# Adding layer 1's result to x1 inside the output tensor, by an accumulating DMA

### What is the reference?

```python
# layer 0: triangle product behind a group norm
x = x + _L0_conv_ref(_gn(x), ...)
# layer 1: spectral convolution with the lowest 12 x 12 modes
x = x + _L1_conv_ref(_gn(x), L1_conv_w_real, L1_conv_w_imag)
return x

def _L1_conv_ref(x, w_real, w_imag):
    x_ft = jnp.fft.fft2(xc, axes=(-2, -1))[:, :, :MODES, :MODES]
    out_ft = jnp.einsum('bcmn,comn->bomn', x_ft, w)
    ...
    return real(ifft2(out_full))
```

### What does the change do?

x1 is stored into the output tensor itself, and the scratch tensor is gone. Layer 1 doesn't load x1. Its result is copied from PSUM to SBUF, the even banks by VectorE and the odd ones by ScalarE, and GpSimd issues for each tile one DMA that adds the tile to the output in DRAM. The 5 SBUF tiles stay.

```diff
-        x1_v = x1_d.rearrange("h w c -> (h w c)").rearrange("(n g p f) -> n p g f", g=TG, p=P, f=WS * C)
+        x1_v = out.rearrange("a h w c -> (a h w c)").rearrange("(n g p f) -> n p g f", g=TG, p=P, f=WS * C)
...
         def _(sp):
...
-            for n in range(2):
-                sp.dma_start(by_group(xt[n]), x_v[n]).then_inc(loaded[n], DMA)
-            sp.wait_ge(z_ready, 1)
-            for n in range(2, XR):
-                sp.dma_start(by_group(xt[n]), x_v[n]).then_inc(loaded[n], DMA)
-            for n in range(NTG):
-                b = n % XR
-                sp.wait_ge(y_done, WS // 2 * n + WS // 2)
-                sp.dma_start(o_v[n], by_group(xt[b])).then_inc(stored[b], DMA)
-                if 1 <= n <= NTG - XR:
-                    b = (n - 1) % XR
-                    sp.wait_ge(stored[b], DMA * ((n - 1) // XR + 1))
-                    sp.dma_start(by_group(xt[b]), x_v[n - 1 + XR]).then_inc(loaded[b], DMA)
-            for b in range(XR):
-                sp.wait_ge(stored[b], DMA * len(range(b, NTG, XR)))
...
         def _(pool):
             pool.memset(spectrum[:, :, :], 0.0).then_inc(cleared, 1)
+            for n in range(NTG):
+                b = n % XR
+                pool.wait_ge(y_dve, WS // 4 * n + WS // 4)
+                pool.wait_ge(y_act, WS // 4 * n + WS // 4)
+                if n >= XR:
+                    pool.wait_ge(stored[b], DMA * (n // XR))
+                pool.dma_start(o_v[n], by_group(yo[b]), accum_op=ALU.add).then_inc(stored[b], DMA)
+            for b in range(XR):
+                pool.wait_ge(stored[b], DMA * len(range(b, NTG, XR)))
...
         def _(pe):
...
-                    if s % 2 == 0 and WS // 2 * n + s // 2 >= 8:
-                        pe.wait_ge(y_done, WS // 2 * n + s // 2 - 7)
+                    if s % 2 == 0 and n > 0:
+                        pe.wait_ge((y_dve, y_act)[s // 2 % 2], WS // 4 * (n - 1) + s // 4 + 1)
...
         def _(act):
...
+            for n in range(NTG):
+                if n >= XR:
+                    act.wait_ge(stored[n % XR], DMA * (n // XR))
+                for s in range(1, WS // 2, 2):
+                    act.wait_ge(y_ready, WS // 2 * n + s + 1)
+                    two = by_group(yo[n % XR])[:, :, 2 * C * s:2 * C * s + 2 * C]
+                    copy(two, ps[s].rearrange("p (g f) -> p g f", g=TG)).then_inc(y_act, 1)
...
         def _(dve):
...
             for n in range(NTG):
-                dve.wait_ge(loaded[n % XR], DMA * (n // XR) + DMA)
-                for s in range(WS // 2):
+                if n >= XR:
+                    dve.wait_ge(stored[n % XR], DMA * (n // XR))
+                for s in range(0, WS // 2, 2):
                     dve.wait_ge(y_ready, WS // 2 * n + s + 1)
-                    two = by_group(xt[n % XR])[:, :, 2 * C * s:2 * C * s + 2 * C]
-                    dve.tensor_tensor(two, ps[s].rearrange("p (g f) -> p g f", g=TG), two, ALU.add).then_inc(y_done, 1)
+                    two = by_group(yo[n % XR])[:, :, 2 * C * s:2 * C * s + 2 * C]
+                    dve.tensor_copy(two, ps[s].rearrange("p (g f) -> p g f", g=TG)).then_inc(y_dve, 1)
```

More of the change, by code:

```diff
@@ L864, in _, with finish_layer0 @@
             dve.tensor_tensor(low, mean, high, ALU.subtract).then_inc(scale_split, 1)
-def finish_layer0(nc, x, mixed_d, gate_d, scale_d, x1_d, fourier_d, keep):
+def finish_layer0(nc, x, mixed_d, gate_d, scale_d, out, fourier_d, keep):
     MR, XR = 4, 4
@@ L1116, in _, with layer1 @@
             link(dve.tensor_reduce(keep.sum_sq[:, :], row_sum[:, :], AX.X, ALU.add))
-def layer1(nc, fourier_d, x1_d, w_real, w_imag, inverse_rows, inverse_columns, out, keep):
+def layer1(nc, fourier_d, w_real, w_imag, inverse_rows, inverse_columns, out, keep):
     NM = MODES
@@ L1155, in layer1 @@
         span = TG * WS * C
-        xt = [t.sb(f"x{b}", [P, span]) for b in range(2)] + [early[:, span * b:span * b + span] for b in range(XR - 2)]
+        yo = [t.sb(f"yo{b}", [P, span]) for b in range(2)] + [early[:, span * b:span * b + span] for b in range(XR - 2)]
         ps = [t.ps(f"ps{k}", [P, L]) for k in range(8)]
@@ L1164, in layer1 @@
         inv_loaded = t.sem("inv_loaded")
-        loaded = [t.sem(f"loaded{b}") for b in range(XR)]
         stored = [t.sem(f"stored{b}") for b in range(XR)]
@@ L1183, in layer1 @@
         y_ready = t.sem("y_ready")
-        y_done = t.sem("y_done")
-        x_v = x1_d.rearrange("h w c -> (h w c)").rearrange("(n g p f) -> n p g f", g=TG, p=P, f=WS * C)
+        y_dve = t.sem("y_dve")
+        y_act = t.sem("y_act")
         o_v = out.rearrange("a h w c -> (a h w c)").rearrange("(n g p f) -> n p g f", g=TG, p=P, f=WS * C)
@@ L1351, in program @@
     gate_d = nc.dram_tensor("gate_d", [2, C, L, H], F32, kind="Internal").ap()
-    x1_d = nc.dram_tensor("x1_d", [L, L, C], F32, kind="Internal").ap()
     fourier_d = nc.dram_tensor("fourier_d", [GROUPS, M2, RG, C], F32, kind="Internal").ap()
@@ L1383, in program @@
             contract(nc, lr_d, mixed_d, scale_d, k)
-            finish_layer0(nc, x, mixed_d, gate_d, scale_d, x1_d, fourier_d, k)
-        layer1(nc, fourier_d, x1_d, ins["L1_conv_w_real"], ins["L1_conv_w_imag"], tab["t_inverse_rows"],
+            finish_layer0(nc, x, mixed_d, gate_d, scale_d, out, fourier_d, k)
+        layer1(nc, fourier_d, ins["L1_conv_w_real"], ins["L1_conv_w_imag"], tab["t_inverse_rows"],
                tab["t_inverse_columns"], out, k)
```

### Where does the old version spend its time?

The page is one execution under the profiler, slowest core; times in us unless marked ns, Lnnn a source line. Parts: engine busy times, 40 slices in busy tenths (PEclk is TensorE's granted clock), DMA queues, the critical chain, the costliest instruction groups (busy, mean ns, idle before and its releaser), DMA issues. The chain is left out here.

```text
span 3149.4 us, 41753 instructions
## 1 busy us (share of the span) xinstructions
PE 2514.5 (80%) x12694; PEld 1856.9 (59%) x12694; DVE 2261.2 (72%) x3681; ACT 1341.8 (43%) x1714; POOL 1327.1 (42%) x1106
## 2 busy tenths in 40 slices
PE   0006999999999979999899997398988898789776
PEld 0004666666666657777777776165655665488664
DVE  7887888888888758888888887576766676416444
ACT  0005888888888855555555554022212222100000
POOL 1007888888888613333333333144444444400000
PEclk9999999999999989999999999699999999859998
DMA  8756888888888666666666664699999999868999
GB/s 357 305 218 243 318 316 313 316 313 309 312 310 311 264 242 249 248 252 249 240 242 249 249 251 168 236 377 371 377 384 379 365 384 393 297 193 330 417 419 407
DMA packets 248407, 958.49 MB, mean 304 GB/s; under 512 B 31218, under 2 KB 31730, under 8 KB 245875
## 3 DMA queue, kind: packets, MB, share of 16 engines
q1 hardware_dynamic: 213936, 885.64, 74.2%
q10 hardware_dynamic: 34370, 71.54, 5.9%
HBM read 549.22 MB, written 407.90 MB: 304 GB/s over the span
## 5 line engine op out<-in xcount | busy, mean ns | idle before, releaser
L806 POOL TENSOR_TENSOR ct_total_sq<-ct_total_sq,ct_o_sq 128x2048 f32<-128x2048 f32 x64 | 306.2, 4784 | 527.0 <-ACT ct_o_sq L790 527.0
L756 PE MATMUL ct_acc_ps<-ct_l_hi,ct_r_hi 128*128 128x512 f32 x1024 | 412.5, 403 | 100.9 <-DVE ct_r_lo L825 80.3
L1072 POOL TENSOR_TENSOR fi_square_sum<-fi_square_sum,fi_square 128x1024 f32<-128x1024 f32 x128 | 302.6, 2364 | 424.5 <-ACT fi_square L1043 424.5
L631 DVE SCALAR_TENSOR_TENSOR pj_lr<-pj_v_ps,layer_b_val,pj_sig 128x1024 f32<-128x1024 f32 x256 | 328.7, 1284 | 166.7 <-ACT pj_sig L568 164.6
L819 DVE SCALAR_TENSOR_TENSOR ct_l_lo<-ct_l,layer_mask_sq,ct_l_hi 128x512 fp32r<-128x512 f32 x256 | 304.4, 1247 | 151.5 <-ACT ct_l_hi L770 151.5
L757 PE MATMUL ct_acc_ps<-ct_l_lo,ct_r_hi 128*128 128x512 f32 x1024 | 405.6, 396 | 0.0
L758 PE MATMUL ct_acc_ps<-ct_l_hi,ct_r_lo 128*128 128x512 f32 x1024 | 405.6, 396 | 0.0
L1043 ACT ACTIVATE fi_square<-fi_x 128x1024 f32<-128x1024 f32 x128 | 135.4, 1058 | 597.9 <-DVE fi_x L1100 588.3
L469 POOL TENSOR_TENSOR pj_x<-pj_x,layer_gn_shift 128x512 f32<-128x512 f32 x256 | 331.0, 1294 | 29.9 <-DVE pj_x L597 29.9
L999 PE MATMUL fi_y_ps<-fi_scaled,layer_w_bd 128*128 128x512 f32 x512 | 278.6, 627 | 71.6 <-DVE fi_scaled L1083 71.4
L1083 DVE TENSOR_TENSOR fi_scaled<-fi_m,fi_s_ps 128x512 f32<-128x512 f32 x256 | 174.3, 681 | 198.1 <-DMA fi_m<-mixed_d 191.7
(11 more groups left out here) (176 smaller groups left out, 4863.6 us busy)
## 6 DMA issues: line engine op xcount, KB each, us to landing
lr_d<-pj_lr SPq DMA_DIRECT2D x128, 1024.0 KB, 5.7
pr_x<-in_x SPq DMA_DIRECT2D x16, 4096.0 KB, 12.5
pj_x<-in_x SPq DMA_DIRECT2D x32, 2048.0 KB, 12.1
gate_d<-pj_gout SPq DMA_DIRECT2D x128, 512.0 KB, 6.7
ct_l<-lr_d SPq DMA_DIRECT2D x64, 1024.0 KB, 7.0
ct_r<-lr_d SPq DMA_DIRECT2D x64, 1024.0 KB, 9.0
mixed_d<-ct_o SPq DMA_DIRECT2D x64, 1024.0 KB, 4.9
fi_m<-mixed_d SPq DMA_DIRECT2D x128, 512.0 KB, 14.3
```

The source lines that it names most:

```text
L631: dve.scalar_tensor_tensor(out=out[:, :, RG * (m % 2):RG * (m % 2) + RG], in0=v_ps[:, :].rearrange("p (q i) -> p q i", i=RG), scalar=keep. ...
L756: pe.matmul(bank, high, l_hi[b][:, :, k, :], start=(k == 0), stop=False)
L806: pool.tensor_tensor(total_sq[:, :, :, :], total_sq[:, :, :, :], om_sq[:, :, :, :], ALU.add).then_inc(total_sq_done, 1)
L1072: pool.tensor_tensor(square_sum[:, :, :], square_sum[:, :, :], square[:, :, :], ALU.add).then_inc(sum_done, 1)
```

### How long did it take before?

| | us |
|---|---|
| median of 3 runs (lowest to highest) | 3149.94 (3147.69 to 3150.25) |
| the profiled execution's own time | 3151.15 |
| its span in the trace | 3149.4 |
| TensorE busy over the span | 2514.5 (80%) |
| VectorE busy | 2261.2 (72%) |
| ScalarE busy | 1341.8 (43%) |
| GpSimd busy | 1327.1 (42%) |
| DMA over the span | 958.49 MB, mean 304 GB/s |

### What did the forecast say?

DMA was taken to bound the output loop, limited by bytes read: first store near 2846, plus 32 x 10.0 = 320, plus 7 for descriptors and last receipt, gives 3173 us. The range was 3140 to 3330.

### Faster or slower?

Slower: a run takes 0.62% more time than it did.

| | before | after |
|---|---|---|
| median of 4 runs, us (lowest to highest) | 3150.1 (3147.69 to 3151.37) | 3172.01 (3166.18 to 3173.39) |
| time / time of before, 95% interval | | 1.0062 (1.005 to 1.0075) |
| the profiled execution's own time / its span, us | 3151.15 / 3149.4 | 3173.39 / 3171.6 |
| DMA traffic in the trace, MB | 958.49 | 891.38 |

The kernel became slower by 0.62%, about 22 us, though the trace counts 67.1 MB less traffic.

The account below looks back on a forecast made before the run.

Parts of the forecast that it names:

- The loop is bound by DMA: Output loop before: DMA share 1.02 at 416 to 419 GB/s; 59 transfers make some 295 of its 312 us.
- A DMA engine is limited by what it reads, so a tile costs 10.0 us: Accumulating store reads the SBUF tile and the same bytes in DRAM: 10.0 us, against 5.0 us for a plain transfer.
- All 32 tiles pay, also the five that were loaded ahead of the loop: Output loop after: every tile costs 10.0 us, including five formerly loaded while DMA was partly idle; 320 us in all.
- None of it can start before the first tile is made: Loop's start: first store waits for TensorE's first tile, 6.9 us, plus copy and issue; from 2837.7 it starts near 2846.
- The terms of the sum: End of the span: first store near 2846, plus 320 for tiles, plus 7 for descriptors and last receipt, gives 3173 us.
- the 7 us for descriptors and receipt: Loop's end: 7 us added after the 320 us of tiles for descriptors and the last receipt.
- The reads overlap and it ends near 3070 us: Rival: accumulating store costs 5.0 us, TensorE bounds the loop at 222 us; chance of faster by over 0.2% was 0.18.
- the case for which the range reached up to 3330: Slow side: accumulating path runs below the plain rate, every 10% adding 32 us; no separate chance given.

### Why was the prediction right?

**The main cause.** An accumulating store costs the DMA engines as much as the load and the store that it replaces, 9.9 us for 2 MiB against 2 x 5.0. The change therefore took no DMA time out of a loop that DMA bounds, and it lost the one part of that time that was free: five loads of x1 that ran ahead of the loop, while layer 1's small work left DMA partly idle (158 GB/s in the last 40 us ahead of the loop before, 1 GB/s after). The kernel went from 3150.1 to 3172.0 us.

**"The loop is bound by DMA."** Right, but for the loop's first 40 us in the kernel before (a DMA share of 0.81). From there DMA is full in both kernels (1.02 and 1.06). With the adding taken out of the changed kernel, and nothing else, it took 3074.1 us: TensorE then worked all the time at 6.9 us a tile.

**"A DMA engine is limited by what it reads, so a tile costs 10.0 us."** It was an assumption. A tile took 9.89 us, and for accumulating stores the runs bear it out:

| transfer of one tile | read, MB | us | read, GB/s |
|---|---|---|---|
| plain load or store, kernel before | 2.10 | 5.0 | 419 |
| bfloat16 tile added to float32 | 1.05 + 2.10 | 7.5 | 420 |
| float32 tile added to float32 | 2.10 + 2.10 | 9.9 | 424 |

Each of the three writes 2.10 MB. If the adding or the writing alone set the pace, the second would cost what the third does. As a rule for every transfer it is too wide: a bfloat16 tile cast to float32 and stored plainly reads 1.05 MB and writes 2.10, and it took some 5 us as well, at 431 GB/s of destination while in flight. What fits all of these is the larger of the bytes read and the bytes written, at 407 to 431 GB/s. Turned round, so that x1 is read from DRAM and added into the tile in SBUF, the transfers still went at 212 GB/s and the kernel took 3174.2 us; so it isn't DRAM being read and written at once. And it isn't GpSimd's way of issuing, since its plain stores of the same tiles landed in 7.0 us. One reading is not told apart from this one: the tile's read at the plain rate (5.0 us in float32, 2.5 in bfloat16), and behind it a fixed 4.9 to 5.0 us a tile in which the destination is read, added to and written. The sums are the same. The Trainium skill, "Collectives: The Full Stack", section "The bandwidth ceiling: the fold count and why AG ≠ RS ≠ AR", says of reductions between cores that the add needs two source reads, that both go through the same ring, and that this halves the rate. This trace agrees on the halving, with 212 GB/s beside 419; no run here shows the ring.

**"All 32 tiles pay, also the five that were loaded ahead of the loop."** Right, and measured from both sides. When the kernel before was made to hold its five early loads back until the loop, it grew by 5 to 13 us (medians 3163.3 and 3152.8), 13.8 us in the traces counted from layer 1's start. When the changed kernel got early loads for its first five tiles, it took 3156.9 us where it had taken 3172.0. Against the kernel before beside it in each case the loss fell from 21.9 us to 4.1; in the traces, from layer 1's start, 426.9 us became 410.9. Both are less than the 25 us that five transfers take. For the loads held back the traces show why: in 40 us near the loop's start the kernel before moved only 307 GB/s, its first loads having been done, and with late loads it moved 408 at the same distance from layer 1's start; that gives back 4.0 MB, two transfers or 10 us. In the changed kernel the five tiles fell from 9.9 us to TensorE's 6.9 us each, which is 15 us.

**"None of it can start before the first tile is made."** Right, and it is the rest of the loss. In the traces layer 1 took 426.9 us after and 406.8 before, 20.1 more. Of this 13.8 are what holding the loads back costs by the traces (5 to 13 by the timed runs, so the split is good to a few us). The other 6.3 are this wait less two smaller items: with late loads DMA starts 94.3 us into layer 1, since a load needs no result, and with the accumulating store 105.7 us, 11.4 later; from there to the end it takes 5.1 us less (321.2 and 326.3), as 32 x 9.89 is less than 64 x 5.0 and no last load and add stand at the end.

**The terms of the sum.** The loop was taken to start at 2837.7 us, as before; it started at 2840.5, because in the profiled execution layer 1 began 2.1 us later and its first load took 0.8 us more. Whether the change has a share in that is open: this load took 11.3 to 11.7 us in the five traces in which SyncE loads no x1 in layer 1, and 10.7 to 10.9 in the three in which it does. The first issue was to come 8.3 us after the loop's start and came at 8.4. The 320 us for the tiles were 316.5, and the 7 us for descriptors and receipt, a figure for which no row was named, were 6.1. The sum gives the end of the span, which was 3171.6. The 3.5 us that the tiles were priced too high and the 0.9 us on the last term are nearly cancelled by the 2.9 us of the later start, and that 3173 stands so close is in that part luck; the changed kernel's own runs lie between 3166.2 and 3173.4.

**"The reads overlap and it ends near 3070 us."** It did not happen; with the adding taken out the kernel took 3074.1 us, so the price put on that case was near, by one run. Nor did the accumulating path run below the plain rate of reading, the case for which the range reached up to 3330: by bytes read it went at 424 GB/s.

### What carries over to other kernels?

Count an accumulating DMA's cost by the bytes that it reads, the destination's included; where a plain transfer writes more than it reads, as one that casts up does, count what it writes. Replacing load, add and store by an accumulating store saved no DMA time here. It also left a copy from PSUM for each add, and the copy takes VectorE as long as the add did (687 and 685 ns). In a loop that DMA bounds, ask instead which of its transfers can run in an earlier stretch where the DMA share is low, and which of its bytes can be made fewer: an accumulating store from a bfloat16 tile took 2.4 us less for each of 32 tiles and brought the kernel to 3095 us, at the price of rounding layer 1's term. A lower byte count in the profile is no sign of less work where a transfer accumulates.

### What did the runs show of the hardware?

- The profile's DMA bytes leave out the read of an accumulating transfer's destination: 212 GB/s at a DMA share of 1.06, and DRAM reads of 482.11 MB when x1 was the destination against 549.22 MB when it was the source. A plain store in its place shows 482.11 MB too.
- GpSimd took 1.28 us to issue an accumulating store of 2 MiB and 0.74 us to issue the plain one.
- An accumulating DMA that casts bfloat16 to float32 ran at 280 GB/s of destination, a third faster than the float32 one. A plain store with the same cast ran at 431 GB/s of destination while in flight, and one without a cast at 407: the cast showed no cost in time, and reading half the bytes no gain.
- In the two stretches of the changed kernel's loop in which TensorE waited for DMA (busy 33 of 40 us and 38 of 50) its granted clock was 0.91 and 0.93, a mean between its levels of 1.2 and 2.4 GHz, and in one such stretch of the kernel before 0.99 (36 of 50). With TensorE busy all the time, in the kernel with the adding taken out, it was 1.00, which is 2.4 GHz.
